# Two fused layers on one core: the causal mask moved to VectorE, and the order of work at the seams between inputs changed

**Profile.** How to read it: one execution, slowest core, us unless ns; L and a number is a source line. 1 busy time by engine, 2 the same in 40 slices (tenths; PEclk the granted TensorE clock), 3 DMA queues, 4 the chain that set the end, 5 groups by cost and what they waited for, 6 DMA issues and landing times.

```text
span 2028.0 us, 43010 instructions
## 1 busy us (share of the span) xinstructions
PE 1951.2 (96%) x12684; PEld 1588.1 (78%) x12684; DVE 1457.5 (72%) x2600; ACT 1302.5 (64%) x2978; POOL 834.3 (41%) x1000
## 2 busy tenths in 40 slices
PE   5999999999999999999989999999999999999998
PEld 4888678888788857888878885788878888588886
DVE  4775468888677457888857745788886773588886
ACT  3664269999555237888835523788884551488885
POOL 2120158888300005777620001577771000177776
PEclk8999999999999999999989999999999999999999
DMA  5330236566222113444412201344442220144442
GB/s 201 117 116 24 91 120 206 197 204 210 94 83 74 41 41 121 153 150 153 151 60 89 79 25 44 130 151 152 150 143 76 79 73 21 48 161 150 152 149 79
DMA packets 119115, 231.00 MB, mean 114 GB/s; under 512 B 10448, under 2 KB 48528, under 8 KB 118928
## 3 DMA queue, kind: packets, MB, share of 16 engines
q1 hardware_dynamic: 119056, 230.26, 34.5%
HBM read 194.05 MB, written 36.18 MB: 114 GB/s over the span
## 4 chain that ended last, share of the span: by engine, by line
PE 64%; issue 22%; ACT 9%; DVE 2%; POOL 2%; ACTq 1%; DMA 0%; POOLq 0%; DVEq 0%
PE bank L655 26%; PE bank L894 9%; PE bank L881 5%; PE bank L870 4%; PE bank L861 3%; PE bank L783 2%; PE both L655 2%; PE bank L775 2%; PE bank L755 2%; PE both L775 2%; PE bank L853 2%; ACT span_b L1158 2%; ACT place L1158 2%; ACT shared L1164 1%; PE bank L797 1%
## 5 line engine op out<-in xcount | busy, mean ns | idle before, releaser
L655 PE MATMUL bank<-xn_r,w_r 128*128 128x512 f32 x2304 | 631.6, 414 | 18.0 <-DVE place L1457 7.2
L655 PEld LDWEIGHTS bank<-xn_r,w_r 128*128 128x128 f32 x2304 | 425.1, 191 | 128.6 <-issue 41.9
L1315 DVE SCALAR_TENSOR_TENSOR conv_acc<-bank,conv_sb,conv_acc 128x511 f32<-128x511 f32 (+2 forms) x408 | 304.3, 746 | 51.0 <-ACT conv_acc L1076 17.3
L534 POOL TENSOR_TENSOR rstd<-var_eps,minus_half 128x4 f32<-128x4 f32 (+2 forms) x12 | 9.7, 809 | 664.0 <-DVE var_eps L1262 664.0
L1012 ACT ACTIVATE place_r<-bank 128x512 fp32r<-128x512 f32 (+1 forms) x320 | 158.1, 556 | 156.6 <-PE bank L655 128.7
L894 PE MATMUL bank<-wo_n,place 128*128 128x256 f32 x1024 | 255.1, 392 | 1.6 <-DVE place L1440 1.6
L1249 DVE TENSOR_TENSOR place_r<-bank,place_r 128x512 fp32r<-128x512 f32 (+1 forms) x320 | 186.7, 632 | 87.7 <-ACT place_r L1012 87.7
L555 POOL TENSOR_TENSOR shared<-shared,c_t 128x768 f32<-128x768 f32 x128 | 234.5, 1832 | 0.0
L894 PEld LDWEIGHTS bank<-wo_n,place 128*128 128x128 f32 x1024 | 184.0, 189 | 42.9 <-issue 21.2
L577 POOL TENSOR_TENSOR sumsq<-sumsq,place 128x512 f32<-128x512 f32 x128 | 163.5, 1277 | 110.6 <-ACT place L1065 110.6
L655 PE MATMUL bank<-place_r 128*128 128x512 f32 (+3 forms) x960 | 193.7, 342 | 9.4 <-DVE place_r L1249 6.8
(11 more groups left out here) (154 smaller groups left out, 3497.6 us busy)
## 6 DMA issues: line engine op xcount, KB each, us to landing
place_r<-cum_rows SPq DMA_DIRECT2D x128, 512.0 KB, 3.8
w_r<-pair_split SPq DMA_DIRECT2D x96, 512.0 KB, 3.7
w_r<-qkv_split SPq DMA_DIRECT2D x48, 512.0 KB, 4.0
pair_split<-w_r SPq DMA_DIRECT2D x32, 512.0 KB, 4.0
qkv_split<-w_r SPq DMA_DIRECT2D x16, 768.0 KB, 3.8
w_r<-qkv_split SPq DMA_DIRECT2D x48, 256.0 KB, 3.2
wo_n<-out_split SPq DMA_DIRECT2D x96, 128.0 KB, 3.5
raw<-in_w_pair SPq DMA_DIRECT2D x32, 256.0 KB, 3.8
```

What stands on the lines that cost most here:

```text
L655: ins = mm(out, lhsT=w(a), rhs=m(b), start=(start and i == 0), stop=(stop and i == 2), **kw)
L1315: stt(out=conv_acc[:, back:W], in0=src[:, 0:W - back], scalar=conv_sb[:, ch, TAPS - 1 - back:TAPS - back], in1=conv_acc[:, back:W], op0=AL ...
```

**Old kernel.**

| what | value |
|---|---|
| time of three runs | 2031.29 us median (2029.26 to 2031.56) |
| the profiled execution, its span | 2029.76 us, 2028.0 us |
| TensorE matmuls busy | 1951.2 us, 96% of the span |
| VectorE, ScalarE, GpSimd busy | 72%, 64%, 41% |
| granted TensorE clock, mean | 0.987 |
| chain of work that ended last | TensorE 64%, issue 22%, ScalarE 9%, VectorE 2%, GpSimd 2% |
| two heads of attention in steady state (1560.96 to 1580.66) | 19.70 us |
| one pair of the second layer in steady state | 7.81 us |
| 40.00 to 181.00, heads of the first input | TensorE busy 138.42 of 141.00 us, VectorE 103.06 |
| 1005.00 to 1037.00, seam between two inputs | TensorE busy 24.89 of 32.00 us, granted clock 0.92 |
| 26.50 to 40.00, set-up | TensorE busy 5.89 of 13.50 us, granted clock 0.62 |
| mask matmuls (line 714) | 256 of 0.23 us each |
| maximum over 512 columns on VectorE (line 1295) | 0.68 us |

**Reference program.**

```python
x = L0_attn_x                                   # (4, 512, 256)
xn = _layernorm(x)
#   k, q, v = W x for 16 heads of 128
#   scores = k q^T; masked = scores * tril - 1e10 * (1 - tril)
#   attn = softmax(masked / sqrt(128)); out = W_O (attn v)
x = x + attention(xn) + xn @ binarized(W0).T + b0
xn = _layernorm(x)
#   gate, x, B, C, dt = in_proj(xn); causal conv of 4 taps; silu
#   chunked state-space scan; hidden = y * silu(gate); hidden /= rms(hidden)
x = x + mamba2(xn) + down(silu(gate_w xn) * (up_w xn))
```

**Patch.**

1. The mask matmul is taken out of `score`. VectorE adds the triangle to the diagonal tile in PSUM (`mask`) before it takes the maximum.
2. Set-up of the first layer's small weights: moved from behind the first head's scores to the end of the first input's attention. At the start ScalarE splits the weights of head 0 before the input, GpSimd no longer makes the input's low part, VectorE does.
3. The parts of the next input go into a tile of their own (`xn_next`, in the place of the attention's probabilities), early in the second layer on ScalarE, after pair 1 and pair 30 on GpSimd; head 0 is projected from there, and a DMA copies it to `xn_r` before the fetch of head 1's weights.
4. `turn_x(b, 0, 0)` and the product that it feeds (`weighted`) go ahead of the transposes and the copy of the next input; ScalarE's `mixes` goes ahead of `growth`.
5. The result is stored in two halves; in the last input TensorE sums the last pair's squares itself.

```diff
@@ maxima (VectorE)
+                def mask(j):
+                    q, bk, at = tiles[j]
                     dve.wait_ge(s_scores_done, N * NT + (j + 1 if bk != 3 else 3))
-                    dve.tensor_reduce(neg_max[:, par, q:q + 1], bank[bk][:, at:at + w], AX_X, ALU.max, negate=True).then_inc(s_max_done, 1)
+                    diag = bank[bk][:, at + q * P:at + (q + 1) * P]
+                    tt(diag, diag, causal_bf[:], ALU.add).then_inc(s_masked, 1)
+                def maximum(j):
+                    q, bk, at = tiles[j]
+                    dve.wait_ge(s_masked, N * NT + j + 1)
+                    dve.tensor_reduce(neg_max[:, par, q:q + 1], bank[bk][:, at:at + (q + 1) * P], AX_X, ALU.max,
+                                      negate=True).then_inc(s_max_done, 1)
+                mask(0)
+                maximum(0)
+                mask(1)
+                mask(2)
+                maximum(1)
+                maximum(2)
+                mask(3)
+                maximum(3)
@@ score (TensorE)
-                    mm3(bank[bk][:, at:at + w], lambda i: q_r[:, i, q * P:(q + 1) * P], lambda i: k_r[:, i, 0:w], True, True)
-                    mm(bank[bk][:, at + w - P:at + w], lhsT=ident_bf[:], rhs=causal_bf[:], start=False, stop=True,
-                       skip_group_check=True).then_inc(s_scores_done, 1)
+                    mm3(bank[bk][:, at:at + w], lambda i: q_r[:, i, q * P:(q + 1) * P], lambda i: k_r[:, i, 0:w], True,
+                        True).then_inc(s_scores_done, 1)
@@ attention_out (TensorE); turn_w0 and VectorE's setup() stood behind the first scores
                     out_heads(t, range(NH - 2, NH))
+                    if first(b) and t == 2:
+                        turn_w0()
@@ next_heads (DMA queue)
                 sp.wait_ge(s_w_used, b * NPAIR + NPAIR - 1 + par)
+                if par == 1:
+                    sp.wait_ge(s_xn_lo, (b * 2 + 3) * KT)
+                    sp.dma_start(xn_r[:].bitcast(F32), xn_next.bitcast(F32)).then_inc(s_xn_copied, 16)
                 qk_fetch(par, par)
                 v_fetch(par, par)
@@ pair (GpSimd)
-                    elif not ahead and not last and par == 0:
-                        xn_low(b * 2 + 2)
                     weigh_c(b, n, par)
                     carry_states(b, n)
+                    if not last and before == 1:
+                        xn_low(b * 2 + 2, xn_next, 0)
+                    if not last and not ahead and par == 0:
+                        xn_low(b * 2 + 2, xn_next, 1)
@@ sequence (TensorE)
                 mamba_start(b)
+                turn_x(b, 0, 0)
                 pe.wait_ge(s_res_ready, b + 1)
                 if not last:
                     turn_norm(b * 3 + 3, range(NT), (6, 7)).then_inc(s_ln_turned, 1)
...
                 if not last:
+                    pe.wait_ge(s_xn_copied, (b + 1) * 16)
                     project_v(b + 1, 0, 0, 0)
@@ start (ScalarE; VectorE now makes the low part of xn)
+            w_high(0, 0, 3 * D)
             xn_half(0, 6)
-            xn_high(0)
-            for h in range(2):
-                w_high(h, h, 3 * D)
+            xn_high(0, xn_r)
+            w_high(1, 1, 3 * D)
@@ sequence (VectorE)
+                weighted(0, 0)
                 mixed(0, 0)
+                if not last:
+                    ln_out(b * 2 + 2, 7)
@@ sequence (ScalarE)
+                mixes(0, 0)
                 growth(0, 0)
-                mixes(0, 0)
```

More of the change, by code:

```diff
@@ L142, in two_layers @@
         prob_r = place_r[:, 8 * W:8 * W + 2 * NP].rearrange("p (i n) -> p i n", i=2)
+        xn_next = place_r[:, 8 * W:12 * W].rearrange("p (i k w) -> p i k w", i=2, k=KT)
         spread = place_r[:, 4 * W:8 * W].bitcast(F32).rearrange("p (a w) -> p a w", a=2)
@@ L190, in two_layers @@
         s_scores_done = sem("scores_done")
+        s_masked = sem("masked")
         s_max_done = sem("max_done")
@@ L258, in two_layers @@
         s_xn_lo = sem("xn_lo")
+        s_xn_copied = sem("xn_copied")
         s_w_hi = sem("w_hi")
@@ L329, in two_layers @@
                        (s_conv_silu, 1), (s_base_done, 1), (s_hid_ready, 1),
-                       (s_ffn_silu, 2), (s_ffn_hid, 2), (s_y_done, 1), (s_out_ready, 2), (s_mix_ready, 1),
+                       (s_ffn_silu, 2), (s_ffn_hid, 2), (s_y_done, 2), (s_out_ready, 2), (s_mix_ready, 1),
                        (s_xdt_half, 1), (s_xdt_ready, 1))
-        POOL_CREDITS = ((s_squared, 1), (s_w_ready, 2), (s_stored, 16))
+        POOL_CREDITS = ((s_squared, 1), (s_w_ready, 2), (s_stored, 32))
         SLOTS = NH + NPAIR
@@ L426, in store @@
             def store(b):
-                sp.wait_ge(s_y_done, b + 2)
-                sp.dma_start(out[bass.ds(b, 1), :, :].rearrange("b (t p) d -> p (b t) d", p=P), x2[:]).then_inc(s_stored, 16)
+                for half in range(2):
+                    sp.wait_ge(s_y_done, b * 2 + half + 3)
+                    sp.dma_start(out[bass.ds(b, 1), half * 2 * P:(half + 1) * 2 * P, :].rearrange("b (t p) d -> p (b t) d", p=P),
+                                 x2[:, half * 2:half * 2 + 2, :]).then_inc(s_stored, 16)
             def first_sequence():
@@ L505, in _ @@
             sequence(NB - 1, True)
-            sp.wait_ge(s_stored, 16 * NB + 16)
+            sp.wait_ge(s_stored, 32 * NB + 32)
         @block.gpsimd
@@ L588, in x_bias, with xn_low @@
                 pool.tensor_tensor(x_sb[:], x_sb[:], b0_bc[:].unsqueeze(1).to_broadcast([P, NT, D]), ALU.add).then_inc(s_x_bias, 1)
-            def xn_low(k):
+            def xn_low(k, dst, d):
                 pool.wait_ge(s_xn_hi, k + 1)
-                for d in range(KT):
-                    pool.tensor_tensor(xn_r[:, 1, d, :], xn_t[:, d, :], xn_r[:, 0, d, :].bitcast(F32), ALU.subtract).then_inc(s_xn_lo, 1)
+                pool.tensor_tensor(dst[:, 1, d, :], xn_t[:, d, :], dst[:, 0, d, :].bitcast(F32), ALU.subtract).then_inc(s_xn_lo, 1)
             def sequence(b, last):
@@ L603, in sequence @@
                 rstd_of(b * 3 + 2, NT - 1, NT)
-                xn_low(b * 2 + 1)
+                for d in range(KT):
+                    xn_low(b * 2 + 1, xn_r, d)
                 if first(b):
@@ L630, in sequence @@
                 add_squares(b, NPAIR - 2)
-                add_squares(b, NPAIR - 1)
+                if not last:
+                    add_squares(b, NPAIR - 1)
                 pool.wait_ge(s_ms_ready, b + 1)
@@ L635, in _ @@
             normalised(0, begin=True)
-            xn_low(0)
             for h in range(2):
@@ L665, in turn_norm, with project @@
                 return ins
-            def project(o, par, m, lows=None):
+            def project(o, par, m, lows=None, src=xn_r):
                 for k in range(KT):
@@ L672, in project @@
                         pe.wait_ge(s_xn_lo, lows + k + 1)
-                    ins = mm3(o, lambda i: w_r[:, par, i, m, k, :], lambda i: xn_r[:, i, k, :], k == 0, k == KT - 1)
+                    ins = mm3(o, lambda i: w_r[:, par, i, m, k, :], lambda i: src[:, i, k, :], k == 0, k == KT - 1)
                 return ins
@@ L680, in w_wait, with project_qk @@
                     pe.wait_ge(w_fetched[par], ((b - 1) * SLOTS + slot - par + 2) * 8)
-            def project_qk(b, h, par, lows=None):
+            def project_qk(b, h, par, lows=None, src=xn_r):
                 N = b * NH + h
@@ L685, in project_qk @@
                 pe.wait_ge(s_v_ev, N + 1 - par)
-                project(bank[0][:], par, 0, lows).then_inc(s_q_done, 1)
+                project(bank[0][:], par, 0, lows, src).then_inc(s_q_done, 1)
                 pe.wait_ge(s_k_ev, N + 1)
-                project(bank[1][:], par, 1).then_inc(s_k_done, 1)
+                project(bank[1][:], par, 1, src=src).then_inc(s_k_done, 1)
             def project_v(b, j, par, bk):
@@ L719, in turn_probs @@
                 pe.wait_ge(s_norm_done, N + 1)
-                pe.wait_ge(s_y_done, b + 1)
+                pe.wait_ge(s_y_done, b * 2 + 2)
                 pe.wait_ge(s_pt_a, N + 1)
@@ L755, in out_heads, with turn_w0 @@
                     mm(bank[t][:, 0:D], lhsT=z_t[:, h, t * P:(t + 1) * P], rhs=wo_sb[:, h, :], start=(h == 0), stop=False)
+            def turn_w0():
+                pe.wait_ge(s_setup_dve, 3)
+                for o in range(KT):
+                    for k in range(KT):
+                        ins = pe.transpose(bank[5][:, k * D + o * P:k * D + (o + 1) * P], w0_sb[:, o, k * P:(k + 1) * P], ident[:])
+                ins.then_inc(s_setup_pe, 1)
+                pe.wait_ge(s_setup_dve, 4)
             def attention_out(b):
-                for t, first in ((2, 0), (0, NH - 2), (1, NH - 2), (3, 0)):
-                    out_heads(t, range(first, NH - 2))
+                for t, begun in ((2, 0), (0, NH - 2), (1, NH - 2), (3, 0)):
+                    out_heads(t, range(begun, NH - 2))
                     pe.wait_ge(s_z_ev, (b + 1) * NH + 1)
                     out_heads(t, range(NH - 2, NH))
+                    if first(b) and t == 2:
```

(90 more changed lines are left out.)

3 lines of the change are left out of this document (removed).

**Estimate beforehand.** The prediction took TensorE, busy 96% of the span, to bound the kernel. Gains of 22 (mask), 10 (start), 9 (seams), 10 (first pairs) and 1 (end) sum to 52 us, giving 1979 us; it predicted 1980, range 1964 to 2000.

**Effect.** Change in run time: -2.3%.

The changed kernel takes 1985.75 us (median of four; the lowest 1984.27) against 2030.28 us before on the same chips, a ratio of 0.977 with a 95% interval of 0.9756 to 0.9784. One of the four executions took 6246.8 us and is left out of the ratio.

The account below looks back on a forecast made before the run.

Parts of the forecast that it names:

- The mask: In the heads' scores: without mask matmuls TensorE gains 0.41 us a head, 26 us over 64 heads, net 22 us.
- late probabilities: In every second head: VectorE's adds end the exponentials some 0.8 us later, short waits give back 4 us.
- The start: Before the first matmul: input's and weights' low parts made side by side end some 3.5 us sooner.
- The set-up of the small weights: At the start: its 6.53 us wait and transposes go, about 8.5 us; some 2 us return in the attention's output.
- The seams: Between inputs: states no longer delayed by GpSimd, 5.5 us gained, 2.5 given back; 9 us over three seams.
- a late copy and fetch: In each seam: the 1 MB copy and head 1's fetch land late for the value projection, giving back 2.5 us.
- The first pair of the second layer: In each of four inputs: the 1.90 us wait and slower clock behind it go, 2.5 us each, 10 us.
- the slower clock: Behind the first pair's 1.90 us wait: counted as gained with that wait, together 2.5 us in each input.
- The end: At the kernel's end: 1 us gained.

**Why the prediction was right, and which step of it was not.**

The main cause of the measured gain is the mask's move off TensorE. In the kernel before, each input's attention, from the first transposed probabilities to the output projection, took 144.7 us; with the change 138.3 us, and with the mask's move as the only change 138.2 us. In four inputs that is 25.5 us of the 43.6 by which the profiled spans differ, and the kernel with the mask's move alone ran in 2008.85 us beside 2031.56. TensorE was idle in these stretches for 2 to 3 of some 140 us, so a matmul that leaves its queue shortens them. What remains comes from the start (10.5 us less 1.5 given back), the seams between inputs (8.2 us) and the first pair of the second layer (0.9 us).

Point by point:

- **The mask, 26 us less 4 for probabilities that come late: 22 expected, 25.5 measured.** The 0.41 us a head was 0.43. The 25.5 us are those of the 60 heads inside the attention stretches; the first heads of the three later inputs gave 0.3 us each more, which the table has under the seams. The 4 us taken off for late probabilities did not come. The adds end the exponentials 0.7 us later (5.02 us after the first score against 4.30). But in the kernel before, in a head of steady state, VectorE waited after its maxima for TensorE's weighed values, which it copies ahead of normalising:

```profile
1566.76 0.69 DVE L1358 COPY shared<-bank 128x512 f32 x1 [1.42 <-PE bank L655]
```

  With the change these values come sooner and the wait is gone, and the normalised probabilities are ready 6.53 us after the first score (1542.44 to 1548.97) where it was 6.62 (1562.22 to 1568.84). With the adds left out altogether the heads took the same 138.3 us; only at the start, where TensorE waits for the first probabilities, did the adds cost it 0.7 us.
- **The start, 3.5 us because VectorE makes the input's low part while GpSimd makes the weights': 2.0 measured.** GpSimd now begins with the weights while VectorE still normalises, and there the two could not work side by side. GpSimd's subtraction of 1.80 us began at 7.95, and VectorE's first product, begun at 8.01, took 1.89 us where its like take 0.40. With GpSimd held back until the normalisation was done, the first projection came at 14.23 instead of 15.64 us, 3.4 us sooner than before the change.
- **The set-up of the small weights, moved from the start to the end of the first input's attention, 8.5 us gained and 2 given back: 8.5 and 1.5 measured.**
- **The seams, 5.5 us for the states that GpSimd no longer delays, less 2.5 for a late copy and fetch, in each of three: 9 expected, 8.2 measured.** From the output projection ahead of the next input's first projection to the one behind it 8.58 us pass where it was 13.56, and the masks that left the seam gave 0.3 us. The late copy and fetch cost about 1.2 us. The prediction left out that GpSimd's low part of the next input, moved behind pair 1 of the second layer, makes pair 2 wait: it took 8.84 us against 7.82.
- **The first pair of the second layer, 2.5 us in each of four inputs: 10 expected, 0.9 measured. This step failed.** It took TensorE's wait of 1.90 us for the weighted x, and the slower clock behind it, as time that would be gained. The wait did go, but the stretch did not end on it. It ends on the convolved x of the next pair, and that comes when ScalarE has worked through its queue. TensorE now waits 0.62 and 1.40 us later in the same pair, and where the granted clock is full the stretch went only from 26.58 to 26.28 us. With 1.3 us of ScalarE's work taken out of that pair, the stretch fell from 26.29 to 25.02 us and the 1.40 us wait was gone. With the old order put back in the changed kernel, the four stretches together took 2.6 us more, and the median time was 1989.34 us against 1985.75, with intervals that overlap. So the order is worth about 3 us, a third of what was expected. The part for the clock was not steady. With the old order and its wait the lower clock came in five of eight such stretches of the second and third input (27.66 to 28.20 us against 26.58 to 26.60), with the new order in none of six. In the first input it came with the new order in two of three traces (28.39 and 28.43 us against 26.85), and one of the two is the trace compared here, which took about 1.5 us off its gain. So it is partly chance that this comparison shows 0.9 us and not more.

- **The end, 1 us for the result in halves and the last squares: 0.5 measured.** From the first output projection of the last input's pairs to the end of the span the kernel took 247.3 us before and 246.8 after.

The terms that missed have opposite signs: 3.5 us too little for the mask; 9.1 too much for the first pair of the second layer, 0.9 for the start with its set-up, 0.8 for the seams, 0.5 for the end; and 0.5 were lost in stretches where nothing was expected. So 52 us were expected where the spans differ by 43.6, and 1980 us where 1985.75 were measured; that the time came so close owes something to the mask's 3.5 us, which made up for a part of the pair's 9.1.

**What to carry to other kernels.**

Where the bounding engine has no idle time, price a small instruction by the distance between its neighbours' starts, not by its own length: a 128-column matmul of another type among the rest cost 0.108 us, though its row says 0.23 us and the next matmul starts 0.04 us after it. Where the engine does idle, its wait is worth only what lies between it and the next wait of the same stretch; before counting it, follow the other engines' queues to the next thing that it needs. Work that is moved from a seam to a quiet-looking place has a price there too: ask who stands behind it in that engine's queue.

**What the runs showed of the hardware.**

- A bf16 mask matmul of 128 columns among fp32r matmuls costs 0.108 us of TensorE's time, a second one right behind it 0.057 us. In the kernel before, the load of the mask's weights starts 0.28 us after the load ahead of it has ended (0.16 us behind the scores of 384 columns). In the changed kernel the next fp32r group's loads follow there after 0.04 us (1542.86 to 1542.90). The lines of the kernel before:

```profile
1562.11 0.54 PEld L655 LDWEIGHTS bank<-place_r 128*128 128x128 f32 x3
...
1562.92 0.10 PEld L714 LDWEIGHTS bank<-causal_bf,ident_bf 128*128 128x128 bf16 x1 [0.28 <-issue]
1562.93 0.23 PE L714 MATMUL bank<-causal_bf,ident_bf 128*128 128x128 bf16 x1
```

  The Trainium skill, "TensorE: Matmul & The Clock Gate", section "Architectural detail: the array is 16× 32×32, not 1× 128×128", says that the queue can pull a load of weights ahead of matmuls still in flight. Before the mask the trace shows no such lead. Whether the type, or the group that the mask adds to, holds the load back was not tried.
- VectorE's product with two per-partition scalars and GpSimd's subtraction did not overlap at the start of the changed kernel: begun 0.06 us after GpSimd's, it ended at 9.90 us, just after GpSimd's end at 9.75, and took 1.89 instead of 0.40 us. The Trainium skill, "SBUF — State Buffer", section "Who interferes with whom", says that the two engines share a port pair, and that beside a VectorE instruction in a mode that uses both pairs, as tensor_scalar can, the instruction that comes first holds the pair to its end while the other is blocked, not slowed. The trace agrees: the product ended 0.15 us after GpSimd's subtraction, which took 1.80 us there and 1.81 us when it ran alone, and with the two kept apart all four products took 1.38 us.
- The DMA copy of 1024 KB from one place of SBUF to another took 5.4 us from issue to landing (the median of three).
